# Layout of the LoRA-A and gate weights, the engine that rounds one block, and the operand of the idle matmuls, in a mixed-LoRA FFN kernel

## The diff under test

The host lays out the 512x252 matrix with rows padded to 256 columns and ordered by partition, so that each partition's share of one half is a single run of 2 KB, where it was two runs of 1,008 bytes. Of the first half ScalarE now rounds block 0 only and GpSimd rounds block 1, after it has placed the blocks of groups 0 to 2; VectorE's remainder and TensorE's second matmul wait for GpSimd's part as well. The idle matmuls read a constant of ones that exists before the kernel body in place of the zeroed tile, whose memset and semaphore go; there are 33 of them in place of 30.

```diff
--- before.py
+++ after.py
@@ -17,7 +17,7 @@
 QUAD = 4
 Q = P // QUAD
 SCALING = 16 / 8
-WARM_UP = 30
+WARM_UP = 33
 BLOCK_BUFS = 4
 Y_BUFS = 4
 
@@ -26,8 +26,9 @@
     ROWS, T = x.shape
     C, NUM_COND, _ = mix_weights.shape
     D_OUT = lora_b.shape[1]
-    HL = hl_wT.shape[1]
-    E = HL // (RANK + 1)
+    HL_ROW = hl_wT.shape[1] * P // T
+    E = HL_ROW // (RANK + 1)
+    HL = E * (RANK + 1)
     ER = E * RANK
     BATCHES = P // C
     GROUPS = ROWS // P
@@ -40,7 +41,7 @@
     out_g = out.rearrange("(g p) t -> g p t", p=P)
     cond_row = condition.rearrange("(a b) -> a b", a=1)
     base_v = base_wT.rearrange("(k p) n -> p k n", p=P)
-    hl_v = hl_wT.rearrange("(k p) n -> p k n", p=P)
+    hl_v = hl_wT.rearrange("p (k n) -> p k n", n=HL_ROW)
     lora_b_v = lora_b.rearrange("(k p) n -> p k n", p=P)
 
     with ExitStack() as ctx:
@@ -59,8 +60,8 @@
         blocks = sb("blocks", [P, BLOCK_BUFS, P])
         y_hi = [sb(f"y_hi{i}", [P, TC, P], F32R) for i in range(Y_BUFS)]
         y_lo = [sb(f"y_lo{i}", [P, TC, P], F32R) for i in range(Y_BUFS)]
-        idle = sb("idle", [P, P], BF16)
-        hl_w = sb("hl_w", [P, TC, HL])
+        ones = nc.const_aps.tensor(1.0, [P, P], BF16)
+        hl_w = sb("hl_w", [P, TC, HL_ROW])
         hl_w_hi = sb("hl_w_hi", [P, TC, HL], F32R)
         hl_w_lo = sb("hl_w_lo", [P, TC, HL], F32R)
         base_w = sb("base_w", [P, TC, D_OUT])
@@ -98,7 +99,6 @@
         yT_of = [yT_ps[g % 2][:] for g in range(GROUPS)]
         yT_of[2] = out_ps[2][:].rearrange("p (k d) -> p k d", k=TC)
 
-        idle_zeroed = sem("idle_zeroed")
         blocks_zeroed = sem("blocks_zeroed")
         cond_loaded = sem("cond_loaded")
         mix_w_loaded = sem("mix_w_loaded")
@@ -107,6 +107,7 @@
         base_w_loaded = [sem(f"base_w_loaded{k}") for k in range(TC)]
         lb_loaded = [sem(f"lb_loaded{n}") for n in range(2)]
         hl_w_hi_ready = sem("hl_w_hi_ready")
+        hl_w_hi_pool_ready = sem("hl_w_hi_pool_ready")
         hl_w_lo_ready = sem("hl_w_lo_ready")
         base_w_hi_ready = sem("base_w_hi_ready")
         base_w_lo_pool_ready = sem("base_w_lo_pool_ready")
@@ -219,6 +220,9 @@
             place(1, 0)
             place(2, 0)
             pool.wait_ge(blocks_placed, 3)
+            pool.wait_ge(hl_w_loaded[0], 16)
+            nc.gpsimd.tensor_copy(hl_w_hi[:, 1, :], hl_w[:, 1, 0:HL]).then_inc(hl_w_hi_pool_ready, 1)
+            pool.wait_ge(hl_w_hi_pool_ready, 1)
             for k in range(POOL_LO):
                 pool.wait_ge(base_w_hi_ready, k + 1)
                 nc.gpsimd.tensor_tensor(base_w_lo[:, k, :], base_w[:, k, :], base_w_hi[:, k, :].bitcast(F32),
@@ -274,9 +278,9 @@
                 nc.scalar.copy(lb_mix[:, 2 * n:2 * n + 2, :], lb[:, 2 * n:2 * n + 2, :]).then_inc(lb_hi_ready, 1)
 
             def hl_w_split(n):
-                half_k = slice(n * TC // 2, (n + 1) * TC // 2)
+                half_k = slice(0, 1) if n == 0 else slice(TC // 2, TC)
                 act.wait_ge(hl_w_loaded[n], 16)
-                nc.scalar.copy(hl_w_hi[:, half_k, :], hl_w[:, half_k, :]).then_inc(hl_w_hi_ready, 1)
+                nc.scalar.copy(hl_w_hi[:, half_k, :], hl_w[:, half_k, 0:HL]).then_inc(hl_w_hi_ready, 1)
 
             def base_w_split(k):
                 act.wait_ge(base_w_loaded[k], 16)
@@ -306,7 +310,6 @@
 
         @block.vector
         def _(dve):
-            nc.vector.memset(idle[:], 0.0).then_inc(idle_zeroed, 1)
             nc.vector.memset(blocks[:], 0.0).then_inc(blocks_zeroed, 1)
             nc.vector.memset(gT_alone[:].bitcast(F32), 0.0).then_inc(third_zeroed, 1)
 
@@ -385,7 +388,9 @@
             def hl_w_split(n):
                 half_k = slice(n * TC // 2, (n + 1) * TC // 2)
                 dve.wait_ge(hl_w_hi_ready, n + 1)
-                nc.vector.tensor_tensor(hl_w_lo[:, half_k, :], hl_w[:, half_k, :],
+                if n == 0:
+                    dve.wait_ge(hl_w_hi_pool_ready, 1)
+                nc.vector.tensor_tensor(hl_w_lo[:, half_k, :], hl_w[:, half_k, 0:HL],
                                         hl_w_hi[:, half_k, :].bitcast(F32), ALU.subtract
                                         ).then_inc(hl_w_lo_ready, 1)
 
@@ -467,6 +472,8 @@
                     if g == 0:
                         pe.wait_ge(hl_w_hi_ready, n + 1)
                     for k in (2 * n, 2 * n + 1):
+                        if g == 0 and k == 1:
+                            pe.wait_ge(hl_w_hi_pool_ready, 1)
                         nc.tensor.matmul(hl[:, 0:HL], y_hi[i][:, k, :], hl_w_hi[:, k, :], start=(k == 0), stop=False)
                     if n == 0:
                         pe.wait_ge(y_lo_ready, g + 1)
@@ -547,9 +554,8 @@
                                             start=False, stop=True)
                 last.then_inc(out_done, 1)
 
-            pe.wait_ge(idle_zeroed, 1)
             for _ in range(WARM_UP):
-                nc.tensor.matmul(gT_ps[:, 0, 0:P], idle[:], idle[:], start=True, stop=True)
+                nc.tensor.matmul(gT_ps[:, 0, 0:P], ones, ones, start=True, stop=True)
             mix(0)
             mix(1)
             project_on_hi(0)
@@ -604,13 +610,17 @@
     lora_bT = np.asarray(L0_ffn_lora_B).transpose(0, 2, 1).reshape(E * R, D_OUT)
     thirds = [lora_bT[P + n * Q:P + (n + 1) * Q] for n in range(3)]
     lora_aT = np.asarray(L0_ffn_lora_A).reshape(E * R, T).T
+    hl_row = 256
+    hl_wT = np.zeros((T, hl_row), np.float32)
+    hl_wT[:, :E * R] = lora_aT
+    hl_wT[:, E * R:E * R + E] = np.asarray(L0_ffn_gate_W).T
     arrays = {
         "x": np.ascontiguousarray(np.asarray(x).reshape(B * C, T)),
         "condition": np.ascontiguousarray(itok_B_0_15),
 
         "mix_weights": np.ascontiguousarray(np.asarray(L0_cond_weights).transpose(1, 0, 2)),
         "base_wT": np.ascontiguousarray(np.asarray(L0_ffn_base_W).T),
-        "hl_wT": np.ascontiguousarray(np.concatenate([lora_aT, np.asarray(L0_ffn_gate_W).T], axis=1)),
+        "hl_wT": np.ascontiguousarray(hl_wT.reshape(T // P, P, hl_row).transpose(1, 0, 2)).reshape(P, T // P * hl_row),
         "lora_b": np.concatenate([lora_bT, thirds[0], *thirds, thirds[1]] + [thirds[2]] * QUAD, axis=0),
     }
     nc = bacc.Bacc("TRN2", target_bir_lowering=False, num_devices=1)
```

## The computation

```python
def cond(x, weights, condition):                       # x [64, 32, 512]
    return einsum('bct,bcd->bdt', x, weights[condition])  # one of 16 32x32 matrices per batch

def ffn(y, base_W, gate_W, lora_A, lora_B):            # y [2048, 512], 28 experts, rank 8
    base = y @ base_W.T
    top_vals, top_idx = top_k(y @ gate_W.T, 2)
    gate_full = zeros(N, 28).at[arange(N)[:, None], top_idx].add(softmax(top_vals))
    h = einsum('nd,erd->ner', y, lora_A) * (gate_full * 2)[:, :, None]
    return base + einsum('ner,eor->no', h, lora_B)

out = x + ffn(cond(x, L0_cond_weights, itok_B_0_15), ...)
```

## The kernel as it stood

| what | value |
|---|---|
| median of 3 runs | 115.79 us (115.68 to 116.5) |
| the profiled execution | 116.18 us, span 114.4 us |
| TensorE matmul busy (PE) | 110.6 us, 97% of the span |
| VectorE, ScalarE, GpSimd busy | 63.9, 38.0, 18.3 us |
| chain that ended last | PE 97%, others 0% |
| granted TensorE clock in all 40 slices | 9 tenths or more |
| GB/s moved in slices 2 to 7 (2.86 us each) | 301, 355, 403, 389, 389, 390 |
| load of hl_w (LoRA-A and gate) | 2 transfers of 252 KB, median 4.2 us from issue to landing |

### Its profile

The page is one execution under the profiler, slowest core; times in us unless marked ns, Lnnn a source line. Parts: engine busy times, 40 slices in busy tenths (PEclk is TensorE's granted clock), DMA queues, the critical chain, the costliest instruction groups (busy, mean ns, idle before and its releaser), DMA issues.

```text
span 114.4 us, 2148 instructions
## 1 busy us (share of the span) xinstructions
PE 110.6 (97%) x688; PEld 97.6 (85%) x688; DVE 63.9 (56%) x238; ACT 38.0 (33%) x105; POOL 18.3 (16%) x72
## 2 busy tenths in 40 slices
PE   6999999999999999999999999999999999999990
PEld 6999889889897888989897888989897898989890
DVE  2166996437456572745436664563616848573651
ACT  4078672505153130605052150605133240513130
POOL 3706797002021100202020200200000000000000
PEclk9999999999999999999999999999999999999999
DMA  1999999300000302010000222002000220700204
GB/s 52 301 355 403 389 389 390 135 3 0 0 6 28 148 8 95 0 67 30 0 0 0 99 85 79 21 0 92 0 0 0 92 97 4 271 0 0 92 34 153
DMA packets 6476, 11.19 MB, mean 98 GB/s; under 512 B 674, under 2 KB 1442, under 8 KB 6466
## 3 DMA queue, kind: packets, MB, share of 16 engines
q1 hardware_dynamic: 6464, 11.07, 26.6%
q10 hardware_dynamic: 2, 0.00, 0.0%
HBM read 6.87 MB, written 4.19 MB: 97 GB/s over the span
## 4 chain that ended last, share of the span: by engine, by line
PE 97%; DVE 0%; issue 0%
PE yT_ps L457 13%; PE out_ps L494 13%; PE out_ps L496 13%; PE out_ps L507 13%; PE hl_ps L470 6%; PE hl_ps L481 6%; PE hl_ps L474 6%; PE out_ps L525 3%; PE out_ps L529 3%; PE out_ps L526 3%; PE out_ps L531 3%; PE out_ps L535 3%; PE gT_ps L518 3%; PE gT_ps L552 3%; PE out_ps L546 1%; PE out_ps L538 1%
## 5 line engine op out<-in xcount | busy, mean ns | idle before, releaser
L494 PE MATMUL out_ps<-base_w_hi,y_hi 128*128 128x512 f32 (+1 forms) x68 | 25.9, 385 | 0.0
L496 PE MATMUL out_ps<-base_w_hi,y_lo 128*128 128x512 f32 (+1 forms) x68 | 25.5, 379 | 0.0
L315 DVE TENSOR_TENSOR y_lo<-yT_ps,y_hi 128x512 fp32r<-128x512 f32 x15 | 10.3, 689 | 26.2 <-ACT y_hi L238 26.2
L238 ACT CAST y_hi<-yT_ps 128x512 fp32r<-128x512 f32 x15 | 8.8, 587 | 43.8 <-PE yT_ps L457 43.8
L204 POOL COPY blocks<-mix_w 32x32 f32 x62 | 14.7, 237 | 50.2 <-PE yT_ps L457 45.8
L457 PEld LDWEIGHTS yT_ps<-blocks,x_all 128*128 128x128 f32 x120 | 16.6, 207 | 1.5 <-issue 0.7
L507 PE MATMUL out_ps<-base_w_lo,y_hi 128*128 128x512 f32 (+1 forms) x68 | 17.4, 380 | 0.0
L457 PE MATMUL yT_ps<-blocks,x_all 128*128 128x128 f32 x120 | 17.3, 293 | 0.0
L496 PEld LDWEIGHTS out_ps<-base_w_hi,y_lo 128*128 128x128 f32 x68 | 12.8, 188 | 2.0
L494 PEld LDWEIGHTS out_ps<-base_w_hi,y_hi 128*128 128x128 f32 x68 | 12.8, 188 | 2.0
L507 PEld LDWEIGHTS out_ps<-base_w_lo,y_hi 128*128 128x128 f32 x68 | 12.3, 188 | 2.4
(11 more groups left out here) (69 smaller groups left out, 140.4 us busy)
## 6 DMA issues: line engine op xcount, KB each, us to landing
x_all<-x SPq DMA_DIRECT2D x16, 256.0 KB, 8.1
out<-result SPq DMA_DIRECT2D x15, 256.0 KB, 2.0
base_w<-base_wT SPq DMA_DIRECT2D x4, 256.0 KB, 5.3
lb<-lora_b SPq DMA_DIRECT2D x2, 512.0 KB, 6.9
hl_w<-hl_wT SPq DMA_DIRECT2D x2, 252.0 KB, 4.2
out<-result SPq DMA_DIRECT2D x2, 128.0 KB, 1.7
mix_w<-mix_weights SPq DMA_DIRECT2D x1, 64.0 KB, 1.8
cond<-condition ACTq DMA_DIRECT2D x1, 0.2 KB
```

What stands on the lines that cost most here:

```text
L238: nc.scalar.copy(y_hi[g % Y_BUFS][:], yT_of[g]).then_inc(y_hi_ready, 1)
L315: nc.vector.tensor_tensor(y_lo[g % Y_BUFS][:], yT_of[g], y_hi[g % Y_BUFS][:].bitcast(F32), ALU.subtract).then_inc(y_lo_ready, 1)
L494: nc.tensor.matmul(out_ps[bank][:, cols], y_hi[i][:, k, :], base_w_hi[:, k, cols], start=(k == 0), stop=False)
L496: nc.tensor.matmul(out_ps[bank][:, cols], y_lo[i][:, k, :], base_w_hi[:, k, cols], start=False, stop=False)
```

## Measured

Run time went up by 0.53%.

| | before | after |
|---|---|---|
| median, beside each other | 116.14 us (115.37 to 116.54, 15 runs) | 116.79 us (116.09 to 117.13, 15 runs) |
| span of the profiled execution | 114.4 us | 115.1 us |
| TensorE matmul busy | 110.6 us | 111.5 us |

The ratio is 1.0053, with a 95% interval of 1.0036 to 1.007: the change made the kernel slower by half a per cent, 0.65 us by the medians.

A forecast was written before the change was run, and what follows sets the result against it. TensorE was taken to bound the kernel, so only an earlier first projection could help; the start's terms summed to 0 to 0.8 us, and 0.5 us off 115.79 us gave 115.3 us, range 114.7 to 115.9.

The forecast's parts named there:

- a gain at the start: Before the first projection: earlier transfer, clock rise and casts together save 0 to 0.8 us, taken as 0.5 us.
- the sum: The start's savings added up: 0 to 0.8 us, of which 0.5 us was taken from 115.79 us.
- That step: From the first projection (7.56 us) on, TensorE's work is untouched, so an earlier projection moves the end nearly one for one.
- The rivals named in the prediction: At the start: clock no earlier or later, three idle matmuls delaying mixing, GpSimd's cast late: 116.1 us; over 1% slower 0.05.
- The transfer term: Load of hl_w between 4 and 6 us: 395 instead of 258 GB/s, halves landing some 0.7 us earlier.
- The clock term: At the first mix instructions: idle matmuls on ones, begun earlier, may bring the clock rise forward, ending mixing up to 1.3 us earlier.

## Looking back

### Why the prediction was wrong

The forecast was 115.3 us, within 114.7 to 115.9 us; measured were 116.79 us. Of the 1.5 us between, 0.65 us is the slowing against the kernel before, 0.5 us a gain at the start that was taken off and didn't come, and 0.35 us the starting point: the forecast reckoned from 115.79 us, a median of three runs, where fifteen runs of the same kernel gave 116.14 us.

**The main cause of the slowing is the address of the tiles behind hl_w, the weights among them, which the sum didn't contain.** TensorE goes from matmul to matmul from the first projection to the end, and the prediction said of this stretch that it was untouched. That step failed. Removing the idle tile (256 bytes per partition) and padding hl_w (64 bytes) moved every tile behind them 192 bytes down, and there the same matmuls run slower: those that stream base_w_lo (what rounding leaves of the base weights) start 233 ns apart where they started 229 ns apart. The eleven groups from the turn of group 2 to that of group 13 take 73.28 us where they took 72.77 us, and from the turn of group 0 to the end it is 0.72 us more. Three runs show it as a cause and not only beside one. With 192 unused bytes that put the tiles back at their old addresses, the changed kernel took 116.1 us and 72.77 us for the eleven groups, against the old kernel's 116.14 us. The old kernel with only its tiles moved 192 bytes down took 116.79 us and 73.28 us, as much as the changed one. The old kernel with its tiles 256 bytes up took 116.24 us and 72.77 us.

The Trainium skill, page "TensorE: Matmul & The Clock Gate", section "Wait — 56ns, not 53.3ns?", gives 215.7 ns from start to start for back-to-back matmuls of 512 columns at 2.4 GHz. The matmuls here, of 512 columns in float32r (the rounded type that the casts write), took 229 ns in the better and 233 ns in the worse placement, both longer than the page's figure; for this kernel the measured ones count.

**The rivals named in the prediction weren't the way it happened.** It expected the time to rise, if it did, to 116.1 us, through a late rise of the clock behind three more idle matmuls, or a late cast by GpSimd. GpSimd's cast began at 6.75 us and ended at 7.15 us, ScalarE's cast beside it began at 6.92 us and ended at 7.32 us, so GpSimd's delayed nothing; mixing began 0.08 us later and group 0 was still turned 0.02 us sooner than before.

**The transfer term was mis-sized.** The prediction let the longer runs bring the rate between 4 and 6 us from 258 to 395 GB/s, and the halves of hl_w (LoRA-A and gate) land some 0.7 us earlier. With runs of 2 KB the rate there was 189 GB/s, and the halves landed 6.6 and 7.3 us into the span, where they had landed at 5.8 and 7.3 us. The rate scatters from trace to trace, 231 to 318 GB/s in five traces with the old layout and 189 to 277 in three with the new, and lies under the 384 to 403 GB/s of 8 to 10 us in all of them. So the rate dips there for another reason, which these runs don't settle. In the changed kernel the median packet of 2,048 bytes took 84 ns, as between 8 and 10 us, but the mean between 4 and 6 us was 151 ns and the longest 1,084 ns: some packets took long, and the trace doesn't show why. A packet of 1,008 bytes took 46 ns (the median between 4.2 and 6.6 us): for 512 small or 256 large ones on 16 engines that is 1.47 or 1.34 us, so 0.13 us is an estimate of what was to be had in packet time. The Trainium skill, page "DMA: Bandwidth & Descriptors", section "Specifications", asks for at least 512 bytes per transfer for line rate. The old runs, of 1,008 bytes, were above that already, and the traces agree in so far as lengthening them brought no higher rate.

**The clock term was right in kind and worth little here.** The prediction read the pace of the first mix instructions as the lower clock level, held until about 7.3 us, and hoped that an earlier rise would end mixing up to 1.3 us sooner. TensorE's mix instructions start about 213 ns apart at the lower level (1.2 GHz) and 112 ns apart at the upper (2.4 GHz). The pace changed at 6.9 us in the old kernel's trace and at 6.6 us in the new one's, after unbroken work from 0.99 and 0.78 us. (The profile's column of the granted clock shows 1.00 between 4 and 6 us too, but the traces' records of that clock begin only at 6.90 and 6.54 us, with the change of pace.) The eight traces don't show that the change sets it: with idle matmuls on ones the pace changed between 4.7 and 6.6 us in three traces, on zeros between 4.1 and 6.9 us in five. The Trainium skill, page "TensorE: Matmul & The Clock Gate", section "What's actually happening", has the place vary by 0.5 us either way; the traces agree that it varies, but spread it over 2.8 us, and the measured spread counts here. But an early change of pace gains little, because the second half of hl_w must land and be rounded before the first projection can be finished. The changed kernel with its tiles put back shows it: there the pace changed at 4.7 us, mixing took 2.24 us and ended 1.0 us sooner than in the old kernel, and TensorE then waited for ScalarE's casts twice, so that group 0 was turned only 0.13 us sooner.

```profile
4.25 2.24 PE L463 MATMUL yT_ps<-blocks,x_all 128*128 128x128 f32 x16
...
7.12 0.47 PE L478 MATMUL hl_ps<-hl_w_hi,y_hi 128*128 128x252 f32 x2 [0.64 <-ACT hl_w_hi L284]
7.22 0.61 ACT L284 CAST hl_w_hi<-hl_w 128x504 fp32r<-128x504 f32 x1 [0.24 <-DMA hl_w<-hl_wT]
...
7.89 0.30 PEld L478 LDWEIGHTS hl_ps<-hl_w_hi,y_hi 128*128 128x128 f32 x2 [0.27 <-ACT hl_w_hi L284]
```

The prediction had the second half landing at 6.6 us and its cast ending at 7.2 us; here it landed at 7.2 us and the cast ended at 7.8 us. In four of the eight traces TensorE stood waiting for this cast, so the landing set the start. In the other four, the old and the changed kernel of the comparison among them, it didn't wait for it: mixing had ended at 7.0 to 7.5 us, and the cast was done 0.1 to 0.2 us before it was needed. The two paths end so close together that shortening one alone gains little. That landing came between 7.0 and 8.4 us in five traces with the old layout and between 7.0 and 7.3 us in three with the new, too few to tell them apart. So of the 0.5 us that the prediction took off, nothing measurable came: with the old addresses, the changed kernel's ratio to the old one was 0.9999 (0.9964 to 1.0033), and its 116.1 us lie above the forecast's range too.

**What stays open.** Why a shift within 256 bytes lengthens the eleven groups by 0.5 to 0.7% isn't shown. Tiles of y, which are loaded as weights, stayed in place in most runs; moving them 64 bytes along with the streamed tiles gave 73.19 us, so neither the streamed tile's remainder by 128 nor the distance to y alone accounts for all the stretches. Which of the shifted tiles matters wasn't tried one by one, and they needn't agree: with the old kernel's tiles 128 bytes up, the matmuls on base_w_hi started 234 and 233 ns apart (230.5 and 229 in the old kernel), but those of the projection on hl_w_hi 115 ns apart where they had been 117.

### What to carry to other kernels

Removing or resizing a tile moves every tile allocated behind it, so a diff that touches no matmul can still change the pace of all of them. When a kernel bound by one engine gets slower evenly, compare the start-to-start time of identical instructions first, and put unused bytes in place of what was removed before judging the change itself. At the start of a kernel, list every path that ends within a few tenths of a microsecond of the last one before counting a gain on any of them.

### What the runs showed of the hardware that wasn't expected

Matmuls of 512 float32r columns that stream base_w_lo took 229 or 232 to 233 ns start to start by where the tiles behind hl_w stood in their partitions. With the y tiles in place, the stretch of eleven groups was 72.77 us for a shift of 0 (two traces) and of +256 bytes, 73.28 us for shifts of -192 (two traces) and +64 bytes, and 73.16 us for +128 bytes. It repeated to 0.01 us between traces, while whole runs of one kernel scattered by about 1 us.
